# Another order of the first jobs, the first batch's transfers and the expert stage in a fused attention and expert kernel

## The edit

- At the start the projection of keys and queries for head group 1 runs ahead of the second latent job. Four projections of the first batch move from steps 0, 2, 6 and 8 to steps 5, 7, 11 and 12.
- SyncE issues the first four spreads before the bulk loads, and ScalarE's queue issues the queries of the first one. The tables, the pad rows, the dummy tile, `b2`, `w2` and `b1` are loaded later.
- TensorE begins with 36 products of a tile of ones with itself, and eight more follow each of the six first jobs; they go to a PSUM bank that the scores overwrite.
- In the expert stage the jobs of the last half batch move one tile later, two routes are issued at each of two steps instead of one at each of four, and SyncE's pads (six instead of five) come behind the loads of all 17 early tiles.
- The first two tiles are turned, and the first up-product runs, among the last three weighings instead of behind them; ScalarE's last copy of the weighed sums comes behind the first relu.

```diff
--- before.py
+++ after.py
@@ -83,8 +83,9 @@
 NEXT_JOBS = {10: ("latent", 0), 14: ("latent", 1), 15: ("v", 0), 16: ("v", 1), 18: ("project", 0, 0),
              20: ("project", 1, 0), 23: ("project", 0, 1), 25: ("project", 1, 1)}
 
-FIRST_JOBS = [("latent", 0), ("project", 0, 0), ("latent", 1), ("project", 1, 0), ("v", 0), ("project", 0, 1)]
-FIRST_STEP_JOBS = {1: ("project", 1, 1), 3: ("v", 1)}
+FIRST_JOBS = [("latent", 0), ("project", 0, 0), ("project", 1, 0), ("latent", 1), ("v", 0), ("project", 0, 1)]
+FIRST_STEP_JOBS = {1: ("project", 1, 1), 3: ("v", 1), 5: ("project", 2, 0), 7: ("project", 3, 0),
+                   11: ("project", 2, 1), 12: ("project", 3, 1)}
 
 
 def numbered(job, b):
@@ -99,10 +100,12 @@
 def job_at(b, n):
 
 
+    if b == 0 and n in FIRST_STEP_JOBS:
+        return numbered(FIRST_STEP_JOBS[n], 0)
     for table, of in ((OWN_JOBS, b), (LATE_JOBS, b - 1), (NEXT_JOBS, b + 1)):
-        if n in table and 0 <= of < B:
+        if n in table and 0 <= of < B and not (b == 0 and of == 0 and table[n][0] == "project"):
             return numbered(table[n], of)
-    return numbered(FIRST_STEP_JOBS[n], 0) if b == 0 and n in FIRST_STEP_JOBS else None
+    return None
 
 
 def step_job(u, kind):
@@ -128,12 +131,12 @@
 TAIL_JOBS = [numbered(LATE_JOBS[n], B - 1) for n in sorted(LATE_JOBS)]
 
 
-TAIL_AT = {0: "turn", 1: "flip", 2: "out", 5: "turnx", 6: "gate", 7: "rank"}
+TAIL_AT = {1: "turn", 2: "flip", 3: "out", 6: "turnx", 7: "gate", 8: "rank"}
 PLAN_AT = (8, 9, 10)
 EARLY_PLAN_AT = (B - 1) * UB + 16
-ROUTE_AT = {8: (0,), 9: (1,), 10: (2,), 11: (3,)}
-PAD_AT = 10
-PADS_ACT = 3
+ROUTE_AT = {9: (0, 1), 10: (2, 3)}
+PAD_AT = 9
+PADS_ACT = 2
 LAST_HALF = B * NQC - 1
 
 
@@ -286,7 +289,7 @@
         w_latent_in, w_kq_in, w_v_in, tables_in = sem("w_latent_in"), sem("w_kq_in"), sem("w_v_in"), sem("tables_in")
         xT_in = [sem(f"xT_in{i}") for i in range(NQC)]
         rope_in = [sem(f"rope_in{i}") for i in range(NQC)]
-        rope_pad, rope_k_in = sem("rope_pad"), sem("rope_k_in")
+        rope_pad, rope_k_in, ones_ready = sem("rope_pad"), sem("rope_k_in"), sem("ones_ready")
         kq_in = [[sem(f"kq_in{i}{c}") for c in range(NQC)] for i in range(NHG)]
         out_w_in, gate_in, mlp_in, pad_in = sem("out_w_in"), sem("gate_in"), sem("mlp_in"), sem("pad_in")
         ident_ready, mask_ready, upper_ready = sem("ident_ready"), sem("mask_ready"), sem("upper_ready")
@@ -364,6 +367,16 @@
                 at = eng.value_load(pad_at[0:1, e:e + 1], min_val=0, max_val=DUMMY)
                 eng.dma_start(by_expert[bass.ds(at, P), :], pad_row[:]).then_inc(padded, 16)
 
+        def spread_keys(eng, b, hg, c):
+            for part in range(2):
+                eng.dma_start(keys[hg][part:P:2, c * QC:(c + 1) * QC].bitcast(F32),
+                              parts[PROJECT_NO[b, hg, c] % 2][0:QROW, part, :].bitcast(F32)).then_inc(kq_in[hg][c], 16)
+
+        def spread_queries(eng, b, hg, c):
+            for row in range(2):
+                eng.dma_start(queries[hg][row:P:2, c].bitcast(F32),
+                              parts[PROJECT_NO[b, hg, c] % 2][QROW:P].bitcast(F32)).then_inc(kq_in[hg][c], 16)
+
         @block.sync
         def _(sp):
             def half(c):
@@ -385,16 +398,12 @@
             def spread(b, hg, c):
 
 
-                i = PROJECT_NO[b, hg, c]
-                up_and_low = parts[i % 2][:].bitcast(F32)
-                sp.wait_ge(lower_part, i + 1)
+                sp.wait_ge(lower_part, PROJECT_NO[b, hg, c] + 1)
                 if b:
 
                     sp.wait_ge(scored, 2 * ((b - 1) * UB + (hg // 2 + 1) * NU))
-                for part in range(2):
-                    sp.dma_start(keys[hg][part:P:2, half(c)].bitcast(F32), up_and_low[0:QROW, part, :]).then_inc(kq_in[hg][c], 16)
-                for row in range(2):
-                    sp.dma_start(queries[hg][row:P:2, c].bitcast(F32), up_and_low[QROW:P]).then_inc(kq_in[hg][c], 16)
+                spread_keys(sp, b, hg, c)
+                spread_queries(sp, b, hg, c)
 
             def load_xT(b):
                 sp.wait_ge(latent_mm, NQC * b)
@@ -407,29 +416,24 @@
                 sp.dma_start(xrow[q][:], io["x_rows"][b * Q + q].rearrange("(t p) w -> p t w", p=P)
                              ).then_inc(x_rows_in[q], 16)
 
-            spread(0, 0, 0)
+            sp.wait_ge(lower_part, 1)
+            spread_keys(sp, 0, 0, 0)
             spread(0, 1, 0)
+            spread(0, 0, 1)
+            spread(0, 1, 1)
             load_xT(1)
-            sp.dma_start(const[:], io["const"]).then_inc(tables_in, 16)
-            spread(0, 0, 1)
+            spread(0, 2, 0)
+            spread(0, 3, 0)
             sp.dma_start(w_o[:], io["W_O"]).then_inc(out_w_in, 16)
             sp.dma_start(gate_wT[:], io["gate_w_T"]).then_inc(gate_in, 16)
             sp.dma_start(gate_bias[:, 0, :], io["gate_b"].to_broadcast([P, E])).then_inc(gate_in, 16)
             sp.dma_start(gate_bias[:, 1, :], io["expert_bias"].to_broadcast([P, E])).then_inc(gate_in, 16)
-            spread(0, 2, 0)
-            spread(0, 1, 1)
+            load_rows(0, 0)
+            spread(0, 2, 1)
+            spread(0, 3, 1)
+            sp.dma_start(const[:], io["const"]).then_inc(tables_in, 16)
+            load_rows(0, 1)
             sp.dma_start(pad_row[:], io["pad_rows"]).then_inc(pad_in, 16)
-            spread(0, 3, 0)
-            load_rows(0, 0)
-            load_rows(0, 1)
-            sp.wait_ge(pad_in, 16)
-            sp.dma_start(by_expert[DUMMY:DUMMY + P, :], pad_row[:]).then_inc(dummy_out, 16)
-            spread(0, 2, 1)
-            sp.dma_start(b2[:], io["b2"].to_broadcast([P, E * D])).then_inc(mlp_in, 16)
-            spread(0, 3, 1)
-            sp.dma_start(w2[:].rearrange("p (e c) d -> p e c d", e=E),
-                         io["w2"].rearrange("e (c p) d -> p e c d", p=P)).then_inc(mlp_in, 16)
-            sp.dma_start(b1T[:], io["b1_T"]).then_inc(mlp_in, 16)
             for b in range(B):
                 if b:
                     for hg, c in ((2, 0), (3, 0), (2, 1), (3, 1)):
@@ -445,6 +449,13 @@
                 if b + 1 < B:
                     spread(b + 1, 0, 1)
                     spread(b + 1, 1, 1)
+                if b == 0:
+                    sp.wait_ge(pad_in, 16)
+                    sp.dma_start(by_expert[DUMMY:DUMMY + P, :], pad_row[:]).then_inc(dummy_out, 16)
+                    sp.dma_start(b2[:], io["b2"].to_broadcast([P, E * D])).then_inc(mlp_in, 16)
+                    sp.dma_start(w2[:].rearrange("p (e c) d -> p e c d", e=E),
+                                 io["w2"].rearrange("e (c p) d -> p e c d", p=P)).then_inc(mlp_in, 16)
+                    sp.dma_start(b1T[:], io["b1_T"]).then_inc(mlp_in, 16)
 
             sp.wait_ge(dummy_out, 16)
             for q in range(Q):
@@ -466,9 +477,8 @@
                 sp.dma_start(w1_tile[c], io["w1"].rearrange("e d f -> (e d) f")[bass.ds(e * D, D), :]
                              ).then_inc(w1_in[c], 16)
             for c in range(EARLY_TILES):
-                if c == RING:
-                    pad(sp, range(E - PADS_ACT))
                 load_tile(c)
+            pad(sp, range(E - PADS_ACT))
             for q in range(Q):
                 sp.wait_ge(routed[q], B * QT * 16)
             sp.wait_ge(padded, E * 16)
@@ -545,9 +555,9 @@
 
         @block.vector
         def _(dve):
+            dve.memset(ones[:], 1.0).then_inc(ones_ready, 1)
             dve.memset(rope_k[:], 1.0).then_inc(rope_pad, 1)
             dve.memset(rope_q[0:QROW, :], 1.0).then_inc(rope_pad, 1)
-            dve.memset(ones[:], 1.0)
             for q in range(Q):
                 dve.memset(hot[q][:], 0.0)
             dve.memset(taken_of[:], 0.0)
@@ -792,7 +802,7 @@
                 clip(u)
                 if step_job(u - 1, "project"):
                     lower(*step_job(u - 1, "project")[1:])
-                if u == 4:
+                if u == 20:
                     dve.wait_ge(tables_in, 16)
                     dve.tensor_copy(upper[:], const[:, CONST["upper"]]).then_inc(upper_ready, 1)
                     dve.tensor_copy(next_row[:], const[:, CONST["region"]]).then_inc(carried, 1)
@@ -967,6 +977,9 @@
             for first_job in FIRST_JOBS:
                 if first_job[0] == "project":
                     upper_of(0, *first_job[1:])
+                if first_job == FIRST_JOBS[1]:
+                    act.wait_ge(lower_part, 1)
+                    spread_queries(act, 0, *first_job[1:])
                 if first_job[0] == "v":
                     v_evac(0)
             for u in range(B * UB):
@@ -979,8 +992,6 @@
                 if job_at(u // UB, u % UB):
                     kind, *which = job_at(u // UB, u % UB)
                     job(kind, which[0])
-            o_evac(sums(B - 1, 1, 1))
-
             def xT_evac(c):
                 act.wait_ge(xs_turned, c + 1)
                 if c >= 2:
@@ -1018,6 +1029,8 @@
             xT_evac(1)
             for c in range(TILES):
```

(27 more changed lines are left out.)

## The computation

```python
# attention, S = 1024, B = 4, 16 heads, 8 + 4 dimensions a head
c_q, c_kv = x @ W_DQ, x @ W_DKV
Q = concat([c_q @ W_UQ, rope(c_q @ W_QR)])            # by head
K = concat([c_kv @ W_UK, rope(x @ W_KR)])             # W_KR part shared by all heads
V = c_kv @ W_UV
scores = clip(Q @ K.T, -80, 80), causal mask
attn = softmax(scores / sqrt(12)) @ V @ W_O
x = layernorm(x + attn)
# feed-forward: every row goes to the one expert with the largest logit
top = argmax(x @ gate_w.T + gate_b + expert_bias)     # 8 experts
y = relu(x @ w1[top] + b1[top]) @ w2[top] + b2[top]   # D = 128, DFF = 512
out = layernorm(x + y)
```

## Baseline

| | before |
|---|---|
| time, median of 3 runs | 491.58 us (490.94 to 492.09) |
| profiled execution: time, span | 486.92 us, 485.2 us |
| PE busy | 430.9 us, 89% |
| VectorE busy | 366.4 us, 76% |
| ScalarE busy | 363.6 us, 75% |
| GpSimd busy | 130.9 us, 27% |
| TensorE busy in 100 to 300 us | 193.8 of 200 us |
| TensorE busy in 25 to 50 us | 19.0 of 25 us, mean granted clock 0.80 |
| TensorE busy in 394 to 410 us | 8.0 of 16 us, mean granted clock 0.83 |

### Profiler output for the unedited kernel

One profiled execution on the slowest core, in us unless ns is written; L12 is line 12 of the kernel. 1 busy time (PEld: TensorE's weight loads), 2 busy tenths in 40 slices (PEclk: granted clock), 3 DMA queues, 4 the chain that ended last, 5 costly groups with the idle time before them and its releaser, 6 DMA issues. The chain is left out here.

```text
span 485.2 us, 12233 instructions
## 1 busy us (share of the span) xinstructions
PE 430.9 (89%) x4175; PEld 228.3 (47%) x4175; DVE 366.4 (76%) x838; ACT 363.6 (75%) x580; POOL 130.9 (27%) x133
## 2 busy tenths in 40 slices
PE   5778999999999999999999999997998993699990
PEld 1333344344435334433443444343443993599980
DVE  3366868898897889899869889898887583456671
ACT  1358899998988989898899989888996651457660
POOL 7000000013114001221220024113012474758883
PEclk9987999999999999999999999999999997989996
DMA  3776683630643174053406604542410344557620
GB/s 96 186 183 150 166 229 66 132 66 13 142 108 107 31 167 94 7 130 85 100 13 153 131 2 106 110 94 76 120 30 4 111 138 122 156 151 204 197 72 11
DMA packets 33180, 51.65 MB, mean 106 GB/s; under 512 B 5675, under 2 KB 16337, under 8 KB 33120
## 3 DMA queue, kind: packets, MB, share of 16 engines
q1 hardware_dynamic: 25520, 37.49, 32.7%
q10 hardware_dynamic: 5328, 9.12, 6.4%
q0 software_dynamic: 2272, 4.27, 2.6%
HBM read 20.82 MB, written 5.33 MB: 54 GB/s over the span
## 5 line engine op out<-in xcount | busy, mean ns | idle before, releaser
L925 ACT ACTIVATE prob<-ring 128x1024 f32<-128x1024 f32 x288 | 277.0, 1036 | 34.1 <-PE ring L1082 32.5
L1100 PE MATMUL o_acc<-prob,v_stat 128*32 128x512 f32 (+3 forms) x1536 | 155.0, 499 | 10.6 <-ACT o_sb L955 6.5
L1082 PE MATMUL ring<-queries,keys 32*128 32x512 f32 (+3 forms) x1536 | 123.0, 384 | 3.7 <-ACT prob L925 3.7
L1082 PEld LDWEIGHTS ring<-queries,keys 32*128 32x128 f32 x1536 | 66.0, 185 | 78.4 <-issue 42.3
L587 DVE TENSOR_SCALAR prob<-prob 128x2048 f32<-128x2048 f32 x64 | 77.4, 1222 | 8.4 <-ACT prob L925 8.2
L601 DVE SCALAR_TENSOR_TENSOR prob<-prob,mask_hi 128x1024 f32<-128x1024 f32 (+1 forms) x80 | 80.4, 1005 | 0.0
L600 DVE TENSOR_SCALAR prob<-prob 128x1024 f32<-128x1024 f32 (+1 forms) x80 | 64.4, 805 | 20.3 <-ACT prob L925 20.1
L498 POOL TENSOR_TENSOR rstd<-var_eps,const 128x4 f32<-128x4 f32 x8 | 14.5, 1811 | 238.3 <-DVE var_eps L644 238.3
L1011 ACT ACTIVATE prob<-ring,b1T 128x128 f32<-128x128 f32 x156 | 44.7, 368 | 32.8 <-PE ring L1197 28.4
L507 POOL DMA_INDIRECT by_expert<-xrow,index x32 | 43.9, 1371 | 79.4 <-DVE index L696 71.8
L1100 PEld LDWEIGHTS o_acc<-prob,v_stat 128*32 128x32 f32 x1536 | 34.4, 109 | 61.0 <-issue 36.6
(11 more groups left out here) (104 smaller groups left out, 301.2 us busy)
## 6 DMA issues: line engine op xcount, KB each, us to landing
queries<-parts SPq DMA_DIRECT2D x64, 256.0 KB, 3.7
v_stat<-in_w ACTq DMA_DIRECT2D x34, 256.0 KB
keys<-parts SPq DMA_DIRECT2D x64, 128.0 KB, 2.4
queries<-by_expert SPq DMA_DIRECT2D x39, 66.0 KB, 2.5
xrow<-in_x_rows SPq DMA_DIRECT2D x8, 264.0 KB, 4.1
xT<-in_x_T SPq DMA_DIRECT2D x8, 256.0 KB, 4.1
v_stat<-in_w SPq DMA_DIRECT2D x5, 256.0 KB
out<-prob,queries POOLq DMA_INDIRECT x39, 3.2
```

The costliest lines, as they stand in the source:

```text
L925: act.activation(prob[u % P_SLOTS][:, 2 * half:2 * half + 2, :].rearrange("p h s -> p (h s)"), slot(u, half)[:], ACT.Exp, scale=SCALE).the ...
L1082: last = pe.matmul(out[:, j % 2 * QC + off:j % 2 * QC + off + w], keys[hg][r, kt * P:(kt + 1) * P], queries[hg][r, qc, part, QC - w:QC], s ...
L1100: last = pe.matmul(o_acc[j * VW:(j + 1) * VW, QC - w:QC], v_stat[b % 2][:, hg, kt, j, :], prob[u % P_SLOTS][:, j, off:off + w], start=begi ...
```

## Forecast, written ahead of the run

TensorE is busy about 97% of the time between the kernel's ends, so only waits at the ends could be won. The start's 8 us and the expert stage's 9.5 us sum to 17.5 us, hence 474 us, between 468 and 480.

## Timing with the edit

The edit saved 4.4% of the run time.

| | before | changed |
|---|---|---|
| time, median of 4 runs | 491.26 us (490.38 to 492.09) | 467.88 us (466.55 to 471.82) |
| ratio | | 0.9563, 95% interval 0.9524 to 0.9602 |
| profiled execution: time, span | 486.92 us, 485.2 us | 466.76 us, 465.0 us |

The kernel became 4.4% faster: 21.5 us by the ratio, 20.2 us between the two profiled spans. The head of the page after the change: span, then busy time, share and instructions of TensorE, its weight loads and the other engines.

What follows compares the result with a forecast made beforehand.

Steps and rivals of the forecast that it cites:

- Only waits at the two ends of the kernel can be won: Whole kernel: TensorE is busy about 97% of the time between the ends, so only waits at the ends can go.
- The products of ones shorten the first jobs, 3.3 us net: Start: about 0.9 us on each of five first jobs, 4.5 us, less an estimated 1.2 us.
- 1.2 us for the delay of the first one: Start: estimated loss because the 36 products of ones end after the first input has landed.
- ScalarE's wait of 4.28 us for a transfer of queries goes: Start: a copy waited for queries queued with bulk loads; the wait and slow matmuls behind it go, 5 us.
- Pads behind the early loads and earlier turns: Expert stage: the tile 12 wait goes and first turns fill another wait; tile 17 comes 9.5 us earlier in all.
- The 7.5 us wait for tile 12: Expert stage: TensorE stood 7.50 us because SyncE issued five pads ahead of tile 12's load; 7.5 us to be won.
- The 1 us forecast for slow matmuls: Expert stage: about 1 us of slow matmuls, to be won together with the wait for tile 12.
- The forecast's three terms: Expert stage: 7.5 us for tile 12's wait, about 1 us of slow matmuls, 2 us from earlier turns and first up-product.
- The forecast's way to the other side: Both ends: products only delay the first jobs, and tile 17's wait replaces the removed one; about 494 us, slower with 0.03.

## Review

### Why the forecast had the direction and the expert stage right, and the start too small

The kernel went from 491.3 to 467.9 us (ratio 0.956), 20.2 us between the two profiles; forecast were 17.5 us and 474 us, 468 to 480 us, so the median lies 0.1 us under the low end of the range. Four parts of the change made the gain. Each was undone alone, and this is what it cost, read at the same points of the profiles: pads ahead of tile 12 again 7.7 us, the four projections of the first batch at their early steps again 6.5 us, no products of ones 5.4 us, the first turns behind the last weighing again 2.6 us. They add up to 22.2 us. Kernels that were alike up to such a point differed there by as much as 1.2 us, so neither the 2 us above the whole nor the tenths of one part mean anything. The other parts (the late jobs one tile later, the routes in pairs, the sixth pad, the later loads of tables and expert weights) were not undone apart.

**Only waits at the two ends of the kernel can be won.** Right. From the turn of batch 0's last sums, at 124.66 and 114.18 us, to the last weighing both kernels took 249.8 us.

**The products of ones shorten the first jobs, 3.3 us net.** The mechanism was right, the size too small. With them a projection's pair of matmuls took 1.10 us at 6.8 us, without them 2.05 to 2.08 us, up to and beyond the first scores. Put into the old order of jobs, as the only difference at the start, they brought the first scores from 20.81 to 16.35 us, and the 4.5 us were still there at the turn of batch 0's last sums. The forecast counted five shortened jobs of the six, and took off 1.2 us for the delay of the first one. No row gave that term, and the runs show less: the first latent job began at 4.5 to 4.9 us with the products and at 4.1 and 4.4 us without. In the new order they were worth 4.2 to 5.4 us, in another way: only 2.7 us by the first scores (18.41 against 21.09 us), as the sixth job stayed slow, and the rest behind them, as without products the slow form lasted until about 29 us there. In the kernel before it had ended at about 22 us:

```profile
20.81 1.23 PE L1082 MATMUL ring<-queries,keys 32*128 32x512 f32 x8
21.97 1.25 PE L1051 MATMUL misc<-latent,w_kq 128*128 128x512 f32 x2
```

The Trainium skill ("TensorE: Matmul & The Clock Gate", Part 1) tells of a clock of 1.2 GHz on an idle engine and 2.4 GHz on a busy one. The ratio of the pairs, 2.05 to 1.10 us, is near to that.

**ScalarE's wait of 4.28 us for a transfer of queries goes, because the spreads come ahead of the bulk loads and four projections move to later steps: 5 us.** The wait went, and the gain was 5.3 to 6.5 us, but the cause named, a query transfer queued with bulk loads, was wrong. With the bulk loads put ahead of the spreads again nothing came back: 466.6 us, no wait of ScalarE. With the loads left behind and only the four projections back at steps 0, 2, 6 and 8 it all came back: 473.8 us, waits of 1.23 and 3.51 us for transfers, TensorE busy for 10.8 instead of 14.6 us between 25 and 40 us. The kernel before shows the same in its own trace: behind the bulk loads its spreads were issued within 0.04 us of the end of the subtraction that they waited for, and a single issue was drawn out (2.76 us, others 1.24 us).

```profile
22.36 0.69 DVE L577 TENSOR_TENSOR parts<-whole_kq,parts 128x512 fp32r<-128x512 f32 x1 [0.69 <-ACT parts L936]
23.08 1.11 SPq L395 DMA_DIRECT2D keys<-parts  x2
...
28.28 0.68 DVE L577 TENSOR_TENSOR parts<-whole_kq,parts 128x512 fp32r<-128x512 f32 x1
29.00 1.10 SPq L395 DMA_DIRECT2D keys<-parts  x2
30.14 2.76 SPq L397 DMA_DIRECT2D queries<-parts  x2
```

The reason stands in the code: a split projection goes through one of two `parts` buffers, and the copy into a buffer waits until the transfers of the projection two before it have landed. Copy (0.63 us), subtraction (0.69 us), some 2.3 us of issue and about 3.8 us to landing follow each other in each buffer, with VectorE's other work between. With the projections at steps 0, 1 and 2 the same buffer was filled again after 7.0 and 9.7 us, each time as soon as its transfers had landed; in the changed kernel the copies came 14.6 and 14.0 us apart and waited for none. The copy stands in ScalarE's program ahead of the next exponential, and the units stop with it; then TensorE, idle for 3.3 us, is slow again (granted clock 0.77 between 25 and 40 us, 1.00 in the changed kernel).

**The new order ahead of the first scores.** The forecast gave it no term, and it costs something: with the first batch's whole order as before, the first scores started at 16.35 us, with the new one at 18.41 us. Later it is won back several times. The trace of the changed kernel shows a chain (ScalarE's query issue and copy, VectorE's subtraction and latent copy, TensorE's values):

```profile
10.18 1.41 ACTq L377 DMA_DIRECT2D queries<-parts  x2
11.64 0.63 ACT L946 ACTIVATE parts<-whole_kq 128x512 fp32r<-128x512 f32 x1 [2.28 <-DVE whole_kq L579]
12.30 0.69 DVE L587 TENSOR_TENSOR parts<-whole_kq,parts 128x512 fp32r<-128x512 f32 x1 [1.56 <-ACT parts L946]
12.91 0.68 DVE L570 TENSOR_TENSOR latent<-misc,rope_k 128x512 f32<-128x512 f32 x1
13.70 1.12 PE L1073 MATMUL misc<-w_v,latent 32*128 32x128 f32 x8 [1.32 <-issue]
```

ScalarE's copy had its input at 10.75 us and began at 11.64 us, behind the issue of the two query transfers. VectorE's subtraction waited for that copy, and the copy of the second latents, which frees `misc` for the values, came behind the subtraction, 1.0 us after its matmuls had ended. TensorE stood for 1.32 us, and the next projection took 2.07 instead of 1.12 us. That the query issue alone is to blame is an argument from this trace; no run took it back apart from the order of the jobs.

**Pads behind the early loads and earlier turns: tile 17, the first of the late tiles, turned 9.5 us earlier.** Nearly right. From the last weighing to tile 17 the kernel took 40.4 instead of 49.8 us, 9.5 us less, and by the other profiles with this stage up to 10.6 us less. The 7.5 us wait for tile 12 is gone: undone alone, the pads cost 7.7 us and the turns 2.6 us, where 7.5 and 2 us were forecast. The 1 us forecast for slow matmuls was not measured apart. The wait for tile 17 grew from 3.01 to 4.95 us, as feared, because the last route still has to land. The forecast's three terms add up to 10.5 us; its 9.5 us allow for that wait without a term for it, and its place for tile 17 came from the issue of the last route at 407 us and 7.25 us more. Set back by the 10.6 us that the start won, that issue was at 408.3 us and tile 17 was turned 6.6 us behind it, at 414.9 us; forecast were 414 to 415 us. That the two misses cancel is luck.

The forecast's way to the other side, in which the wait for tile 17 takes the whole gain back, is refuted. (The 494 us given for it do not follow from its terms either: 1.2 us on 491.6 us give 492.8 us.) With the pads ahead again the wait for tile 12 was 8.84 us and tile 17 came 7.7 us later, since VectorE's and GpSimd's work on the tiles, and the last routes behind it, wait along with TensorE. And it is not only the issue of the pads (5.84 us) that held tile 12: SyncE had stood 42.5 us for their places until 388.5 us, and tile 12's load, issued at 375.4 us in the changed kernel, stood behind them. In the kernel before it stood 43.3 us for them.

So the start was forecast at 8 us and was 10.5 us, the expert stage at 9.5 us and was 9.5 us.

### What to carry to other kernels

Where an engine waits for a transfer, look at what the wait guards before blaming the traffic: here it guarded the reuse of one of two buffers, and calling the jobs less often cured it, while moving other loads did nothing that could be measured. A wait can cost more than its length: 4.7 us of ScalarE's waits came with a loss of 5.3 to 6.5 us, as the matmuls behind them ran slow for some microseconds. Price a warm start by how long the slow form really lasts (here until 22 us in one order of the jobs and until 29 us in another), not by the jobs that it was meant for. In a queue that issues in program order, put what is needed last behind what is needed first, and check that the engines which produce the later wait's condition do not themselves stand in the earlier one.

### What the runs showed of the hardware that was not expected

- Where the kernel began without the products of ones, the profile listed a granted clock of 1.00 for the first 25 us, though pairs of matmuls took 2.05 to 2.08 us there and 1.13 us at 35.8 us: in this stretch the durations tell more than the recorded clock. (The same page of the Trainium skill, "Seeing it yourself", warns that these records can be unreliable; this trace agrees.)
- After only 1.32 us without work, and in spite of eight products of ones, one projection at 15.7 us took 2.07 us in the changed kernel; the four other kernels with the products and this order of the first jobs show the same (1.32 or 1.33 us, then 2.07 or 2.08 us; granted clock of the first 25 us 0.93). With the first batch's order of before the gap was 0.45 us, the same job took 1.12 us, and the listed clock was 1.00.
- The same 36 products did not bring the short form forward to the same moment each time: in four kernels with the same start the first latent pair behind them took 1.08, 1.30, 1.61 and 1.73 us.
- 785.5 KB of bulk loads (three loads of 256, 256 and 273.5 KB) issued ahead of the third spread left the transfers of keys about as quick (median 2.5 against 2.4 us to landing).
